# Self-attention with fp32 scores of four heads on their own 32 lanes

### What does this kernel compute?

```python
qkv = x @ in_proj_w.T + in_proj_b
q, k, v = jnp.split(qkv, 3, axis=-1)          # each to (b, s, 16, 16)
scores = jnp.einsum('bqhd,bkhd->bhqk', q, k) * d ** (-0.5)
scores = jnp.where(_mask(s)[None, None], -jnp.inf, scores)
attn = jax.nn.softmax(scores, axis=-1)
ctx = jnp.einsum('bhqk,bkhd->bqhd', attn, v).reshape(b, s, e)
return ctx @ out_proj_w.T + out_proj_b
...
x = _layernorm(x + _L0_attn_ref(x, ...))
x = _layernorm(x + _L0_xattn_ref(x, ctx_1024, ...))
x = _layernorm(x + _L0_ffn_ref(x, ...))
x = _layernorm(x + _L1_attn_ref(x, ...))
x = _layernorm(x + _L1_xattn_ref(ctx_1024, x))
x = _layernorm(x + _L1_ffn_ref(x, ...))
```

### Which lines change?

Q and K stay in SBUF as fp32, each head padded from 16 to 32 lanes by zero columns of the weights, four heads to 128 partitions, two batches deep. The score matmuls read one head's 32 partitions each, and the four heads of a set lie on different rows of the array. The splits into parts, the stores of parts and the loads of stacks are gone; the maxima go in as one fp32 row of each head by a DMA of the SyncE queue instead of three bf16 rows. The Q and K projections are 64 jobs instead of 32. Pieces are 48 a group instead of 38, one head each. In a step TensorE now does scores and pieces of heads 0, 2, 1, 3, the diagonal masks, the weighting of the step before, the same for heads 2, 0, 3, 1, and the job.

```diff
...
+KEY_CHUNKS = ([(t, 0, P * (t + 1)) for t in (3, 2, 1, 0)] + [(t, 512, P * (t + 1)) for t in (7, 6, 5, 4)] + [(t, 0, 512) for t in (4, 5, 6, 7)])
+FIRST_HEADS, LAST_HEADS = (2, 3), (0, 1)
+HEAD_ORDER = FIRST_HEADS + LAST_HEADS
...
+def chunk_at(G, k):
+    g, c = (G + 1, k + AHEAD) if k + AHEAD < NKC else (G + 2, k + AHEAD - NKC)
+    return (g, c) if g < GROUPS else None
...
+    if g == 3 and b < B - 1:
+        return {0: ("qk", b + 1, 0, 2, 1), 1: ("qk", b + 1, 1, 2, 0), 3: ("qk", b + 1, 1, 2, 1), 4: ("qk", b + 1, 0, 3, 0),
+                5: ("qk", b + 1, 0, 3, 1), 7: ("qk", b + 1, 1, 3, 0), 9: ("qk", b + 1, 1, 3, 1)}.get(k)
...
+FIRST_JOBS = ([("x", 0, c, half) for half in range(2) for c in range(CH)] + [("qk", 0, f, 0, half) for half in range(2) for f in range(2)]
+              + [("v", 0, i) for i in range(4)] + [("qk", 0, f, g, half) for g in range(1, NG) for f in range(2) for half in range(2)]
+              + [("maxima", 0)])
+BEGUN = 8
...
-                    dve.tensor_copy(env.w_inT[:, c, 0:2 * D].rearrange("p (f d h) -> p f d h", f=8, d=HD0),
-                                    qk.rearrange("p (f h d) -> p f d h", f=8, h=GH)).then_inc(kept, 1)
-                    dve.tensor_copy(env.w_inT[:, c, 2 * D:3 * D], env.ps[:, c * 1024 + 2 * D:c * 1024 + 3 * D]).then_inc(kept, 1)
+                    dve.tensor_copy(env.w_qk[:, c, :, :].rearrange("p n (h r) -> p (n h) r", r=HEAD_ROWS)[:, :, 0:HD0],
+                                    qk.rearrange("p (n d) -> p n d", d=HD0)).then_inc(kept, 1)
+                    dve.tensor_copy(env.w_vT[:, c, :], env.ps[:, c * 1024 + 2 * D:c * 1024 + 3 * D]).then_inc(kept, 1)
...
-        Qs = sb("Qs", [P, NG, GH, S], BF16)
-        Ks = env.XT[:].rearrange("p c n -> p (c n)").bitcast(BF16).rearrange("p (g h n) -> p g h n", g=NG, h=GH)
+        Qs = sb("Qs", [P, 2, NG, S])
+        Ks = env.XT[:].rearrange("p c n -> p (c n)").rearrange("p (r g n) -> p r g n", r=2, g=NG)
...
-                def store_parts(b, n):
...
-                def load_stack(b, g):
...
                 raw = env.cross_raw
+                def place_maxima(G):
+                    sp.wait_ge(dve_kept, kept_by_dve(JOB_NO[("maxima", G)] + 1))
+                    for h in range(GH):
+                        lane = HEAD_ROWS * h + HD0
+                        sp.dma_start(Qs[lane:lane + 1, (G // NG) % 2, G % NG, :].rearrange("o (t q) -> o t q", q=P),
+                                     nmT[TB * h:TB * h + TB, :]).then_inc(nm_loaded, 16)
...
-                def split_rest(b, n, half):
...
-                def split_high(b, n, half):
...
+                def keep_qk(b, f, g, half):
+                    act.wait_ge(job_done, JOB_NO[("qk", b, f, g, half)] + 1)
+                    act.activation((Qs, Ks)[f][:, b % 2, g, 512 * half:512 * half + 512], banks[:, job_bank(("qk", b, f, g, half)), :],
+                                   ACT.Identity, bias=env.b_qk[:, NG * f + g:NG * f + g + 1]).then_inc(act_kept, 1)
...
-                            if h == 2:
-                                keep(job_at(G, k))
+                        keep(job_at(G, k))
...
-                def split_middle(b, n, half):
...
-                def maxima(G, i):
...
+                def maxima(G, c):
+                    tile, k0, k1 = KEY_CHUNKS[c]
+                    for pos, h in enumerate(HEAD_ORDER):
+                        i = GH * (NKC * G + c) + pos
+                        dve.wait_ge(s_done, i + 1)
+                        if c == 0 and pos == 0 and G > 0:
+                            dve.wait_ge(nm_split, G)
+                        dve.tensor_reduce(nm[:, k0 // 512, h, tile:tile + 1], piece_at(i)[:, 0:k1 - k0], AX.X, ALU.max,
...
+                                          negate=True).then_inc(s_maxed, 1)
+                def split_maxima(G):
+                    dve.wait_ge(s_maxed, GH * NKC * (G + 1))
+                    if G > 0:
+                        dve.wait_ge(job_done, JOB_NO[("maxima", G - 1)] + 1)
...
+                        dve.wait_ge(far_set, 1)
+                    dve.tensor_tensor(nmp[:].rearrange("p (h t) -> p h t", t=TB), nm[:, 0, :, :], nm[:, 1, :, :], ALU.min).then_inc(nm_split, 1)
...
-                def project_qk(b, n, half):
-                    m = ORDER[n]
+                def project_qk(b, f, g, half):
                     for c in range(CH):
-                        mm = pe.matmul(banks[:, job_bank(("qk", b, n, half)), :], env.w_inT[:, c, m * P:(m + 1) * P],
+                        mm = pe.matmul(banks[:, job_bank(("qk", b, f, g, half)), :], env.w_qk[:, c, NG * f + g, :],
                                        xT[:, c, half * 512:half * 512 + 512], start=c == 0, stop=c == CH - 1)
                     mm.then_inc(job_done, 1)
...
-                def piece(G, i):
...
+                def head_lanes(h):
+                    return slice(HEAD_ROWS * h, HEAD_ROWS * h + HEAD_ROWS)
+                def piece(G, c, pos):
+                    tile, k0, k1 = KEY_CHUNKS[c]
+                    i, r, b, g = GH * (NKC * G + c) + pos, head_lanes(HEAD_ORDER[pos]), (G // NG) % 2, G % NG
+                    if c == 0 and pos == 0:
+                        pe.wait_ge(act_kept, kept_by_act(JOB_NO[("qk", G // NG, 1, g, 1)] + 1))
+                    if i >= 3:
+                        pe.wait_ge(s_maxed, i - 2)
+                    diag = k1 == P * (tile + 1)
+                    mm = pe.matmul(piece_at(i)[:, 0:k1 - k0], Qs[r, b, g, tile * P:(tile + 1) * P], Ks[r, b, g, k0:k1], start=True, stop=True)
+                    if not diag:
+                        mm.then_inc(s_done, 1)
+                def late_keys(G, c, first):
+                    tile, k0, k1 = KEY_CHUNKS[c]
+                    if k1 == P * (tile + 1):
+                        for pos in (first, first + 1):
+                            o = piece_at(GH * (NKC * G + c) + pos)
+                            mm = pe.matmul(o[:, k1 - k0 - P:k1 - k0], env.identb[:], env.mask_qk[:], start=False, stop=True, skip_group_check=True)
+                            mm.then_inc(s_done, 1)
                 def scores(G, k, h):
...
                     q0, q1 = max(512 * c, P * j), 512 * (c + 1)
                     n = GH * (NS * G + k) + h
                     if k == 0 and h == 0:
-                        pe.wait_ge(nm_loaded, 48 * (G + 1))
+                        pe.wait_ge(nm_loaded, 64 * (G + 1))
                     if n >= 3:
                         pe.wait_ge(exp_done, n - 2)
-                    o = scores_at(G, k, h)
-                    mm = pe.matmul(o[:, 0:q1 - q0], Ks[0:ROWSM, G % NG, h, j * P:(j + 1) * P], Qs[0:ROWSM, G % NG, h, q0:q1], start=True, stop=True)
+                    o, r, b, g = scores_at(G, k, h), head_lanes(h), (G // NG) % 2, G % NG
+                    mm = pe.matmul(o[:, 0:q1 - q0], Ks[r, b, g, j * P:(j + 1) * P], Qs[r, b, g, q0:q1], start=True, stop=True)
                     mm.then_inc(t_done, 1)
...
+                for n in range(BEGUN):
+                    first_job(n)
+                n = BEGUN
+                for c in range(NKC):
+                    chunk_alone(0, c)
+                    while n < len(FIRST_JOBS) - 1 and n < BEGUN + 2 * (c + 1):
+                        first_job(n)
+                        n += 1
                 all_kept_before(len(FIRST_JOBS) - 1)
                 turn_maxima(0)
-                for i in range(3, AHEAD):
-                    piece(1, i)
+                for c in range(AHEAD):
+                    chunk_alone(1, c)
                 all_kept_before(len(FIRST_JOBS))
-                pe.wait_ge(ones_set, 3)
+                pe.wait_ge(ones_set, 4)
                 for G in range(GROUPS):
-                    if G == 1:
-                        pe.wait_ge(more_ones, 3)
                     for k in range(NS):
...
+                        chunk, job = chunk_at(G, k), job_at(G, k)
+                        for a in range(2):
+                            scores(G, k, a)
+                            if chunk:
+                                piece(*chunk, a)
+                        if chunk:
+                            late_keys(*chunk, 0)
                         if G + k > 0:
                             weigh(*((G, k - 1) if k > 0 else (G - 1, NS - 1)))
+                        for a in range(2, GH):
+                            scores(G, k, a)
+                            if chunk:
+                                piece(*chunk, a)
+                        if chunk:
+                            late_keys(*chunk, 2)
+                        if job:
+                            all_kept_before(JOB_NO[job])
+                            begin(job)
...
```

More of the change, by code:

```diff
@@ L31 @@
 NG = H0 // GH
-ROWS = 6 * HD0
-ROWSM = ROWS + 3
+HEAD_ROWS = 32
 KV = 77
@@ L105, in masked_to @@
     return len(DIAG) * G + sum(d <= k for d in DIAG)
[L108 to L121, removed]
+NKC, NS, GROUPS = len(KEY_CHUNKS), len(PV_STEPS), B * NG
+AHEAD = 4
+def chunk_at(G, k):
```

(157 more changed lines are left out.)

88 lines of the change are left out of this document (26 added, 62 removed).

### Where does the old version spend its time?

One profiled execution on the slowest core, in us unless ns is written; L12 is line 12 of the kernel. 1 busy time (PEld: TensorE's weight loads), 2 busy tenths in 40 slices (PEclk: granted clock), 3 DMA queues, 4 the chain that ended last, 5 costly groups with the idle time before them and its releaser, 6 DMA issues. The chain is left out here.

```text
span 2187.9 us, 28819 instructions
## 1 busy us (share of the span) xinstructions
PE 1853.9 (85%) x8960; PEld 1074.6 (49%) x8960; DVE 1604.1 (73%) x4000; ACT 1071.5 (49%) x2744; POOL 625.0 (29%) x952
## 2 busy tenths in 40 slices
PE   6999999999997699999989989798897300699997
PEld 3354444544435366666744434575444100376675
DVE  3877868768743378888754888665888699699995
ACT  2466666667673265556623877342333300245443
POOL 5123232132110012112100450142323003367775
PEclk8899999999999799999989999899999555799999
DMA  8435154055010700000000000003001100000000
GB/s 187 86 58 89 30 85 84 9 98 85 2 59 20 228 2 1 1 1 1 1 1 0 0 0 0 20 0 94 1 18 30 25 0 21 16 15 15 15 16 20
DMA packets 57054, 78.53 MB, mean 36 GB/s; under 512 B 21332, under 2 KB 46283, under 8 KB 53195
## 3 DMA queue, kind: packets, MB, share of 16 engines
q1 hardware_dynamic: 52075, 73.83, 16.1%
q10 hardware_dynamic: 4832, 2.92, 0.5%
HBM read 49.28 MB, written 27.06 MB: 35 GB/s over the span
## 5 line engine op out<-in xcount | busy, mean ns | idle before, releaser
L554 DVE TENSOR_REDUCE nm<-banks 128x1 f32<-128x512 f32 (+3 forms) x608 | 368.8, 656 | 128.4 <-PE banks L750 103.3
L494 ACT ACTIVATE PT<-banks 128x512 f32<-128x512 f32 (+3 forms) x768 | 345.2, 493 | 189.6 <-PE banks L763 176.1
L1757 PE MATMUL banks<-XT,wguT 128*128 128x512 f32 x576 | 253.6, 603 | 8.5 <-ACT room L1749 5.0
L763 PE MATMUL banks<-Qs,XT 99*128 99x512 bf16 (+3 forms) x768 | 249.0, 331 | 10.4 <-ACT PT L494 10.1
L746 PE MATMUL banks<-XT,Qs 96*128 96x512 bf16 (+3 forms) x768 | 235.6, 338 | 20.3 <-DVE nm L554 11.0
L1208 ACT ACTIVATE Pr<-banks,nmx 128x77 f32<-128x77 f32 x512 | 159.0, 329 | 86.4 <-DVE nmx L1080 86.3
L426 POOL TENSOR_SCALAR_AFFINE_SELECT PT<-PT 128x512 f32<-128x512 f32 x128 | 81.3, 635 | 375.3 <-ACT PT L494 375.3
L1757 PEld LDWEIGHTS banks<-XT,wguT 128*128 128x128 f32 x576 | 111.3, 194 | 148.6 <-issue 133.3
L778 PE MATMUL banks<-PT,V 128*32 128x512 f32 (+3 forms) x1536 | 163.7, 498 | 0.0
L2609 PE MATMUL banks<-wguT,h_xqT 128*128 128x352 f32 x512 | 159.7, 465 | 0.1
L763 PEld LDWEIGHTS banks<-Qs,XT 99*128 99x128 bf16 x768 | 73.5, 98 | 172.9 <-ACT PT L494 121.8
(11 more groups left out here) (348 smaller groups left out, 3738.0 us busy)
## 6 DMA issues: line engine op xcount, KB each, us to landing
parts_d<-part SPq DMA_DIRECT2D x96, 128.0 KB, 2.4
Qs<-parts_d SPq DMA_DIRECT2D x96, 128.0 KB, 5.1
XT<-parts_d SPq DMA_DIRECT2D x16, 384.0 KB, 9.5
vw_d<-room SPq DMA_DIRECT2D x32, 154.0 KB
X<-in_x_dram SPq DMA_DIRECT2D x4, 1024.0 KB, 10.9
XT<-parts_d SPq DMA_DIRECT2D x16, 256.0 KB, 6.3
out_dram<-vt_xo SPq DMA_DIRECT2D x32, 128.0 KB, 1.7
D_d<-costs SPq DMA_DIRECT2D x4, 648.0 KB, 8.9
```

The costliest lines, as they stand in the source:

```text
L494: act.activation(PT[:, K % 3, h, 0:n], scores_at(G, k, h)[:, 0:n], ACT.Exp, scale=HD0 ** -0.5).then_inc(exp_done, 1)
L554: dve.tensor_reduce(out, a, AX.X, ALU.max, negate=True).then_inc(s_maxed, 1)
L763: mm = pe.matmul(o[:, 0:q1 - q0], Ks[0:ROWSM, G % NG, h, j * P:(j + 1) * P], Qs[0:ROWSM, G % NG, h, q0:q1], start=True, stop=True)
L1757: mm = pe.matmul(ps[:, m, :], env.wguT[:, c, k, m * P:(m + 1) * P], env.XT[:, c, BLK * b:BLK * b + BLK], start=c == 0, stop=c == CH - 1)
```

### How fast was the old version?

| | before |
|---|---|
| median time, us | 2192.45 |
| profiled execution: own time, us | 2189.65 |
| profiled execution: span, us | 2187.9 |
| TensorE busy, us (share of the span) | 1853.9 (85%) |
| VectorE busy, us | 1604.1 (73%) |
| ScalarE busy, us | 1071.5 (49%) |
| GpSimd busy, us | 625.0 (29%) |
| DMA moved, MB | 78.53 |

### Faster or slower?

The edit cost 11.7% of the run time.

The kernel became slower: 2448.68 us, the median of 4 runs (2447.04 to 2453.31), against 2193.02 us before; the ratio is 1.1166 with a 95% interval of 1.1146 to 1.1186. The profiled execution has a span of 2447.2 us, 259.3 more than before.

The account below looks back on a forecast made before the run. The prediction took TensorE to bound the attention stage. It summed +57 (projections), +25 (scores) and +20 (waits), less 10 at the start and up to 20 of slack, to about +70 us: 2260 us, range 2190 to 2335.

Parts of the forecast that it names:

- TensorE bounds the stage, and the direction is slower: Attention stage: TensorE, busy 37.9 of a steady 40 us, sets the time; chance 0.78 that the kernel gets slower.
- Doubled projections, 55 to 60 us: Q and K projections: padding heads from 16 to 32 lanes doubles them, adding 55 to 60 us, nearly all on TensorE's path.
- Two score sets of a wide step cost 1.8 to 2.1 us instead of 1.76, in all 25 us (5 to 50): Attention scores: fp32 in two sets of four overlapping row tiles, 5 to 50 us more over sixteen groups; 25 in the sum.
- The new place of the weighting, 20 us of waits: Between a step's halves: on diagonal steps weighting waits for two exponents and the mask, partly filled by projections; 20 us allowed.
- Less 10 us at the start, less 20 us of slack that the added work fills: Start and attention stage: stack loads that held TensorE 9.5 us go, saving 10; added work fills up to 20 of slack.
- The way to the faster side, 2175 us: Whole kernel: row tiles overlap fully, the new order fills every wait, start 30 us shorter; about 2175 us, chance 0.18 faster.

### Why was the prediction wrong?

A set here is the two scores and two pieces of a half step, each on its own 32 rows of the array (a row tile); a batch is four of the sixteen groups. The main cause of the slowdown is that a stage which TensorE bounds now makes its scores in fp32. The sets of a steady batch took 96.3 us where the stacked bf16 matmuls took 73.1, an estimated 93 us over four batches, the largest part of the 255.7. With Q, K and the maxima in bf16, and tiles and order as they are, they took 48.0 us, and the kernel 2259.74 us instead of 2448.68, which is 188.9 less: the fp32 records make the sets long, not the row tiles. The doubled projections come next: with half of each left out the kernel took 2390.27 us, 58.4 less. A third part is the clock: with score matmuls that nobody reads added to the last steps it took 2421.57 us, 27.1 less.

- *TensorE bounds the stage, and the direction is slower.* Right. In a steady 40 us TensorE went from 37.88 to 39.95 us busy while VectorE went from 32.34 to 18.76.
- *Doubled projections, 55 to 60 us.* Right: 58.4 us by the run, 16.2 us a batch by the trace.
- *Two score sets of a wide step cost 1.8 to 2.1 us instead of 1.76, in all 25 us (5 to 50).* This is the step that failed. It was right that four row tiles overlap: a wide set that starts together takes 1.07 us. But the cost was taken in proportion to the columns and with every set overlapping in full. At 2.1 us a wide step the 36 wide-equivalent steps of a batch make 76 us; they took 96.3. Of the 20 us that were missing, about 6 are the part of a set that doesn't depend on its width: that part is 0.22 us, so a set of 128 columns takes 0.43 us and not a quarter of 1.07, and all sets at their shortest make 82 us. About 12 of the other 14 lie in sets whose four matmuls did not start together; by the code each waits for its own bank to be read out. The price of before was low as well: 1.76 us a step make 63 us a batch, and it took 73.1. Scores and pieces grew by 23.2 us a batch, an estimated 93 us over four, almost four times the term.
- *The new place of the weighting, 20 us of waits.* Wrong in sign: moved back behind all four heads, it made the changed kernel 64.4 us slower (2513.09 us). A set of 384 columns then took 1.50 us instead of 0.86, as two of its matmuls started 0.4 us late; by the code's waits, their banks were not free.
- *Less 10 us at the start, less 20 us of slack that the added work fills.* The first did not come: the first group's masks began 33.2 us later. The loads of the stacks are gone, but the first group's pieces and twice the projections stand there instead; with half of each projection left out the masks began 11.6 us earlier. The clock was at half from 74.7 us to beyond the first mask at 110.15, 35 us; the kernel before had 27 us of half clock ahead of its first mask. How the rest divides was not tried. As to the slack, TensorE's idle time in a steady 40 us did fall from 2.12 to 0.05 us, but it saved nothing that can be seen: the masks and small jobs grew by 4.6 and 3.7 us a batch. Whether that comes from the more frequent change between tilings was not tried.
- *The clock.* The prediction had no term for it. In the last sixteen steps, which have no pieces, two row tiles ran at a time, and the clock went from 1.0 (2.4 GHz) to 0.5 (1.2 GHz) from 839.2 to 907.5 us. With score matmuls added on the other two tiles it stayed at 1.0 there; whether the rows in use or the added work decides it stays open.
- *The way to the faster side, 2175 us.* It does not come out of the terms given. With the sets at +5 us, the projections at +57, no waits, 30 us less at the start and 20 of slack, the sum is +12, about 2204 us, so by its own prices even the most favourable case was slower than before.

The Trainium skill's page "TensorE: Matmul & The Clock Gate", Part 3 on packing small matmuls, gives 3.07 times for four row tiles of 32 rows and 512 columns. The trace agrees roughly: two wide fp32 projections at full height took 1.91 us from start to start, so four would take 3.8, and a row-tile set takes 1.07 at best (3.6 times) and 1.21 on average (3.2 times). The Trainium skill's page "TensorEngine Tiling (Array Packing)", under PSUM Bottleneck, says that tiling speeds up TensorE but not the reading of PSUM, which may become the limit. The trace agrees in part: sets with staggered starts, which by the code's waits come from banks not yet read out, hold about 12 of the 96 us a batch above the shortest of their width.

### What carries over to other kernels?

Price a packed matmul by the set and not by the column: each set of row tiles pays a fixed amount, and its overlap holds only when all operands and banks of the set are ready at once. Padding a contraction to fit tiles is paid again where the padded operand is made, here by doubled projections. Look at the stretches where a packed stage runs at its edges with half its tiles, since they can also lose the clock, as here for 68 us.

### What did the runs show of the hardware?

- A set of four fp32 row tiles of 32 rows took 0.43, 0.64, 0.85 and 1.07 us at best for 128 to 512 columns: 0.21 us for 128 columns and 0.22 us that stay.
- Two diagonal mask matmuls at full height between row-tile sets took 0.22 us from their start to the start of the next work (502.45 to 502.67 us with the weighting moved back). The 128 masks of a batch took 13.5 us after the change and 8.9 before it.
- With two of four fp32 row tiles at work the granted clock fell to 0.5 (839.2 to 907.5 us); with matmuls added on the other two it stayed at 1.00 in the window 840 to 880 us. Four row tiles did not always hold it: with bf16 row tiles the clock also fell for short stretches within the stage, such as 246.1 to 256.4 us. At half clock the first record of a wide fp32 score lasts 1.22 us instead of 0.69 (at 104.21 us of the changed kernel).
